# Bare weight codes, features on the partitions, and a rotation shared by ScalarE, GpSimd and VectorE

**Trace summary.** The page is one execution under the profiler, slowest core; times in us unless marked ns, Lnnn a source line. Parts: engine busy times, 40 slices in busy tenths (PEclk is TensorE's granted clock), DMA queues, the critical chain, the costliest instruction groups (busy, mean ns, idle before and its releaser), DMA issues.

```text
span 1927.2 us, 26815 instructions
## 1 busy us (share of the span) xinstructions
PE 1769.6 (92%) x10344; PEld 1210.9 (63%) x10344; DVE 1049.8 (54%) x1691; ACT 805.4 (42%) x1665; POOL 574.5 (30%) x465
## 2 busy tenths in 40 slices
PE   5788899899899899899899899898899999999998
PEld 4676686686677677677677668667677434344443
DVE  6235445535535535544544544546555797968941
ACT  2015405504514513523532541543001486858874
POOL 2335424524533533532532542544100100000300
PEclk9989999999999999999999999999899999989999
DMA  4001201100200200110110111020400220304001
GB/s 146 33 1 39 72 1 39 55 17 28 66 17 12 72 28 12 55 44 11 57 44 1 55 39 53 12 96 16 75 1 1 51 35 17 63 2 68 23 2 44
DMA packets 35563, 72.30 MB, mean 38 GB/s; under 512 B 6768, under 2 KB 10096, under 8 KB 35440
## 3 DMA queue, kind: packets, MB, share of 16 engines
q1 hardware_dynamic: 35440, 70.60, 13.1%
HBM read 55.63 MB, written 2.10 MB: 30 GB/s over the span
## 4 chain that ended last, share of the span: by engine, by line
PE 80%; DVE 8%; ACT 6%; issue 3%; DMA 1%; POOL 1%; SPq 0%; ACTq 0%; DVEq 0%
PE big L231 11%; PE big L233 10%; PE big L232 10%; PE cb L1438 9%; PE cb L1630 7%; PE tb L1614 5%; PE tb L1425 5%; PE cb L231 4%; PE cb L233 4%; PE cb L232 4%; PE big L1529 3%; ACT prob L1069 3%; DVE nmax L775 2%; PE cb L1614 1%; DVE st_w L657 1%
## 5 line engine op out<-in xcount | busy, mean ns | idle before, releaser
L1234 POOL TENSOR_TENSOR prob<-prob,prec 128x640 f32<-128x640 f32 (+7 forms) x256 | 292.9, 1148 | 434.7 <-DVE prec L748 432.9
L930 DVE TENSOR_REDUCE mpart<-big 128x2 f32<-128x1024 f32 x256 | 310.6, 1225 | 69.5 <-PE big L1529 68.1
L1438 PE MATMUL cb<-pT,v 128*128 128x512 f32 (+3 forms) x768 | 308.7, 488 | 0.9
L1183 ACT ACTIVATE prob<-tb 128x512 f32<-128x512 f32 x409 | 228.4, 598 | 81.5 <-PE tb L1614 67.6
L1069 ACT ACTIVATE prob<-big,nmax 128x640 f32<-128x640 f32 (+7 forms) x256 | 188.8, 740 | 145.6 <-DVE nmax L775 144.7
L775 DVE TENSOR_REDUCE nmax<-big 128x1 f32<-128x640 f32 (+7 forms) x256 | 192.1, 753 | 63.3 <-PE big L1413 59.6
L231 PE MATMUL big<-kT_hi,qT_hi 128*128 128x512 f32 (+3 forms) x384 | 187.8, 489 | 34.7 <-ACT prob L1069 33.3
L1425 PE MATMUL tb<-ident,prob 128*128 128x128 f32 x1152 | 190.5, 276 | 31.4 <-DVE pT L789 31.4
L231 PE MATMUL big<-w_hi,xnT_hi 128*128 128x512 f32 (+1 forms) x512 | 174.4, 341 | 10.3 <-POOL wo_lo L1208 9.5
L1529 PE MATMUL big<-kst,qst 48*128 48x512 f32 x512 | 179.0, 458 | 3.9 <-DVE mpart L930 3.6
L1425 PEld LDWEIGHTS tb<-ident,prob 128*128 128x128 f32 x1152 | 131.9, 141 | 79.8 <-ACT pT L1078 43.7
(11 more groups left out here) (232 smaller groups left out, 3225.5 us busy)
## 6 DMA issues: line engine op xcount, KB each, us to landing
st_codes<-in_qkv_codes SPq DMA_DIRECT2D x32, 384.0 KB, 3.1
st_scales<-in_qkv_scales SPq DMA_DIRECT2D x32, 384.0 KB, 3.8
st_codes<-in_o_codes SPq DMA_DIRECT2D x32, 256.0 KB, 2.6
st_scales<-in_o_scales SPq DMA_DIRECT2D x32, 256.0 KB, 3.4
qst<-comp_hi SPq DMA_DIRECT2D x64, 64.0 KB, 2.4
kst<-comp_hi SPq DMA_DIRECT2D x64, 64.0 KB, 2.4
x<-in_x SPq DMA_DIRECT2D x4, 512.0 KB, 5.5
wqk_f<-in_wqk SPq DMA_DIRECT2D x4, 512.0 KB, 4.6
```

The source lines that it names most:

```text
L930: V.tensor_reduce(mpart[:, m % 2, 2 * p:2 * p + 2, i, kc:kc + 1], bank[:].rearrange("p (h n) -> p h n", h=2), AXX, ALU.max, negate=True).t ...
L1234: G.tensor_tensor(p, p, prec[:, k:k + 1].to_broadcast([P, n]), ALU.mult).then_inc(S["norm_done"], 1)
L1438: T.matmul(cb[u % 2][:, lo:], v0[:, j], pT[:, n % NPT, lo:], start=j == 0, stop=j == CH * (c + 1) - 1).then_inc(S["step_done"], 1)
```

**Timings so far.**

- time, median of 3 runs: 1923.71 us (1922.58 to 1926.59)
- the profiled execution: 1929.15 us, span 1927.2 us, granted clock 0.987
- busy: PE, DVE, ACT, POOL: 1769.6 (92%), 1049.8 (54%), 805.4 (42%), 574.5 (30%) us
- chain that ended last: PE 80%, DVE 8%, ACT 6%, issue 3%, DMA 1%, POOL 1%
- one period of a group (602.3 to 752.9 us): split of the low parts of the q, k, v weights, GpSimd: 4 of 128x768, 1819 ns each
- the same period: ScalarE copy of 128x512 to the high part of a query head: 599 ns each
- the same period: normalisation of probabilities, GpSimd, longest form (128x1024): 1894 ns each
- from 1300 us on (layer two), PE busy: 186.46 of 200.00 us, then 410.89 of 427.00 us

**Computes.**

```python
def _dequant(codes, scales):
    w = codes.astype(jnp.float32) - 8.0
    return w * jnp.repeat(scales, GS, axis=0)      # GS = 128

def _rope(x):
    ...
    re = xe * cos - xo * sin
    ro = xo * cos + xe * sin
    return jnp.stack([re, ro], axis=-1).reshape(x.shape)

q = _rope(heads(hidden_states @ _dequant(q_codes, q_scales)))
k = _rope(heads(hidden_states @ _dequant(k_codes, k_scales)))
v = heads(hidden_states @ _dequant(v_codes, v_scales))
...
scores = jnp.einsum('bhqd,bhkd->bhqk', q, k) * scale + mask[None, None]
attn = jax.nn.softmax(scores, axis=-1)
out = jnp.einsum('bhqk,bhkd->bhqd', attn, v)
return out @ _dequant(o_codes, o_scales)
```

**Change tried.** Queries and keys are projected with features on the partitions: bare codes (code minus 8, exact in the rounded format, one part) are the stationary operand, the high and the low part of the input the moving one, two passes of 512 columns for each of the four blocks of input rows. A scale is then one number per partition: ScalarE scales the first of four partial products out of PSUM, VectorE adds the three others. ScalarE copies the two halves of the result crosswise, GpSimd multiplies by cosines and by sines and adds. The result already lies as the transposes left it, so these go. Values are projected for two groups at once. The list is now one for all groups, laid out by a table of places; projections and score rows take turns in the two big buffers. VectorE copies every fourth turned step, before every third; there are 5 buffers for them, before 6. Host code lays out codes, scales and tables to match.

```diff
-            def dequantise(used, width):
-                V.scalar_tensor_tensor(st_w[:, :width], st_codes[:, :width], -8.0, st_scales[:, :width],
-                                       ALU.add, ALU.mult).then_inc(S["st_deq"], 1)
+            def dequantise(n):
+                if piece[0] == "c":
+                    V.tensor_scalar(wc[:, c % 3].rearrange("p k n -> p (k n)"), st_codes[:], -8.0, None, ALU.add
+                                    ).then_inc(S["st_deq"], 1)
+                    return
...
-            def project(g):
-                for t in range(NT):
-                    three(ps[:, :QC], [(h, l, w_hi[:, k, :QC], w_lo[:, k, :QC]) for k, (h, l) in enumerate(xnT(t))])
-                    three(ps[:, QC:GC], [(h, l, w_hi[:, k, QC:], w_lo[:, k, QC:]) for k, (h, l) in enumerate(xnT(t))]
-                          ).then_inc(S["proj_done"], 1)
+                elif what == "P":
+                    g, s, b, half = a
+                    slot_free(pe, step)
+                    for k in range(2 * half, 2 * half + 2):
+                        bank = ps[:, k % 2 * HID:(k % 2 + 1) * HID]
+                        T.matmul(bank, w[:, k], xnT_hi[:, k, cols], start=True, stop=False)
+                        ins = T.matmul(bank, w[:, k], xnT_lo[:, k, cols], start=False, stop=True)
+                    ins.then_inc(S["proj_done"], 1)
+                if what == "V":
+                    three(slot(step)[:, :2 * HD], [(h, l, wv0_hi[:, k], wv0_lo[:, k]) for k, (h, l) in enumerate(xnT(t))]
+                          ).then_inc(S["values_done"], 1)
...
-                    V.tensor_tensor(rot1[:].rearrange("p (h i) -> p h i", i=HALF),
-                                    ps[:, :RC].rearrange("p (h i) -> p h i", i=HALF), cs, ALU.mult)
-                    V.scalar_tensor_tensor(r2[:, :, 0], src[:, :, 1], -1.0, sn, ALU.mult, ALU.mult)
-                    V.tensor_tensor(r2[:, :, 1], src[:, :, 0], sn, ALU.mult).then_inc(S["rot_mul"], 1)
+                elif what == "A":                                   # VectorE
+                    for k in range(2 * half, 2 * half + 2):
+                        if k == 0:
+                            continue
+                        if k > 1:
+                            dve.wait_ge(S["part_added"], 3 * u + k - 1)
+                        V.scalar_tensor_tensor(part[:, u % 2], ps[:, k % 2 * HID:(k % 2 + 1) * HID], channel_scales(g, s, k),
+                                               part[:, u % 2], ALU.mult, ALU.add).then_inc(S["part_added"], 1)
...
+                elif what == "A":                                   # ScalarE
+                    if not half:
+                        A.activation(part[:, u % 2], slot(("P", *a))[:, :HID], ACT.Copy, scale=channel_scales(g, s, 0)
+                                     ).then_inc(S["part_first"], 1)
+                elif what == "D":
+                    act.wait_ge(S["part_added"], 3 * u + 3)
+                    if u:
+                        act.wait_ge(S["rot_done"], u)
+                    A.activation(crossed[:HALF], part[HALF:, u % 2], ACT.Copy)
+                    A.activation(crossed[HALF:], part[:HALF, u % 2], ACT.Copy).then_inc(S["crossed_done"], 1)
...
-            def rotate(g):
-                for t in range(NT):
-                    G.tensor_tensor(rot[:, t], rot1[:], rot2[:], ALU.add).then_inc(S["rot_added"], 1)
+                if what == "R":
+                    pool.wait_ge(S["part_added"], 3 * u + 3)
+                    G.tensor_tensor(rotated(s, b), part[:, u % 2], cos[:, cols], ALU.mult).then_inc(S["cos_done"], 1)
+                    pool.wait_ge(S["crossed_done"], u + 1)
+                    G.tensor_tensor(crossed[:], crossed[:], sin[:, cols], ALU.mult).then_inc(S["sin_done"], 1)
+                    pool.wait_ge(S["sin_done"], u + 1)
+                    G.tensor_tensor(rotated(s, b), rotated(s, b), crossed[:], ALU.add).then_inc(S["rot_done"], 1)
...
-                        for i in range(CH):
-                            ins = T.transpose(qk_bank[m][:, i * P:(i + 1) * P],
-                                              rot[:, b * CH + i, s * HD:(s + 1) * HD], ident[:])
-                        ins.then_inc(S["qk_turned"], 1)
...
+        def slot_free(engine, step):
+            n = item_index[step]
+            last = items[n - 2]
+            if last[0] == "S":
+                engine.wait_ge(S["exp_done"], NS * last[1] + s_index[last[2:]] + 1)
+            elif last[0] == "V":
+                engine.wait_ge(S["v_hi_done"], NT * last[1] + last[2] + 1)
+            else:
+                engine.wait_ge(S["part_added"], 3 * unit_index[last[1:4]] + (3 if last[4] else 1))
...
+                for n in range(STEPS):
+                    place_step(NT + n, "T", g, h, c, j)
+                for n in range(NS):
+                    place_step(ROWS_AT[n], "S", g, *divmod(n, NT))
+                for n, unit in enumerate(units):
+                    for half in range(2):
+                        place_step(PARTS_AT[2 * n + half], "P", *unit, half)
+                        place_step(SUMS_AT[2 * n + half], "A", *unit, half)
+                    place_step(CROSSED_AT[n], "D", *unit)
+                    place_step(ROTATED_AT[n], "R", *unit)
+                for n, (s, b) in enumerate(turned_units):
+                    place_step(SPLIT_AT[n], "C", g, s, b)
```

More of the change, by code:

```diff
@@ L244, in first_bank @@
             return big[w // 2][:, HID:]
-        mix, order = [], []
+        start, layer = [], []
+        s_index, t_index, item_index = {}, {}, {}
+        unit_index, turn_index = {}, {}
+        staged = []
         out_tiles = [*range(CH, NT), *range(CH)]
-        s_index, t_index = {}, {}
-        def schedule():
[L256 to L285, removed]
@@ L287, in build_program, with add @@
-        schedule()
-        def later_softmax(steps):
+        raw_place = {RF: 0, 0: 1, 1: 2}
+        columns = [RF, *range(RF)]
+        def add(into, *step):
+            what = step[0]
+            if what == "S" and step[1] == 0:
+                s_index[step[2:]] = len(s_index)
+            if what in ("S", "P", "V"):
+                item_index[step] = len(item_index)
+            if what == "P" and step[4] == 0:
+                unit_index[step[1:4]] = len(unit_index)
+            if what == "C":
+                turn_index[step[1:]] = len(turn_index)
+            if what == "T" and step[1] == 0:
+                t_index[step[2:]] = len(t_index)
+            if what == "W":
+                step = ("W", len(staged))
+                staged.append(latest[-1])
+            into.append(step)
@@ L291, in later_softmax @@
             held, late = [], []
-            for step in steps:
+            for step in program:
+                while held and step in item_index and item_index[held[0]] < item_index[step] - 1:
+                    late.append(held.pop(0))
                 if step[0] == "S":
@@ L295, in later_softmax @@
                     continue
+                if step[0] == "T" and step[4] == 0:
+                    late += held
+                    held = []
                 late.append(step)
-                if step[0] in "QTO":
+                if step[0] in ("T", "O"):
                     late += held
@@ L484, in pair_rows @@
             return slice(64 * (h % 2), 64 * (h % 2) + rows)
[L487 to L495, removed]
         block = ctx.enter_context(nc.Block())
@@ L515, in _, with stage @@
                 sp.dma_start(dst, src).then_inc(S["ffn0_loaded"], 16)
-            for dst, src in ((mask_f, d["mask"]), (cos[:], d["cos"]), (sin[:], d["sin"])):
+            for dst, src in ((mask_f, d["mask"]), (cos[:], d["cos"]), (sin[:], d["sin"]), (qk_scales[:], d["qk_scales"])):
                 sp.dma_start(dst, src).then_inc(S["const_loaded"], 16)
[L519 to L541, removed]
+            def stage(n):
+                kind, g, i = staged[n]
+                if n:
+                    sp.wait_ge(S["st_deq"], n)
+                if kind == "c":
+                    sp.dma_start(st_codes[:], d["qk_codes"][g, columns.index(i)]).then_inc(S["st_loaded"], 16)
+                    return
+                sp.dma_start(st_codes[:], d[kind + "_codes"][g, i]).then_inc(S["st_loaded"], 16)
+                sp.dma_start(st_scales[:], d[kind + "_scales"][g, i].partition_broadcast(P)).then_inc(S["st_loaded"], 16)
+            late = piece_index["o", KVH - 1, 2] + 1
+            for n in range(late):
+                stage(n)
+            sp.wait_ge(S["qk_lo"], UNITS)
             sp.dma_start(wr_f[:], d["wr"].rearrange("(k p) n -> p k n", p=P)).then_inc(S["wr_loaded"], 16)
@@ L552, in _ @@
             sp.dma_start(bv[:], d["bv"].partition_broadcast(P)).then_inc(S["bias_loaded"], 16)
-            group(KVH - 1, True)
+            for n in range(late, len(staged)):
+                stage(n)
             sp.wait_ge(S["step_done"], STEPS * KVH)
@@ L804, in _, with reciprocal @@
-            project_out_of_psum(0)
```

(196 more changed lines are left out.)

568 lines of the change are left out of this document (263 added, 305 removed).

**Effect.** New time over old: 0.9269, so faster.

The changed kernel takes 1785.99 us (median of four runs, 1781.22 to 1790.08), the kernel before 1925.03 us beside it. The ratio is 0.9269, 95% interval 0.9248 to 0.929, so 7.3% or 139 us less. The profiled execution took 1781.22 us and its span is 1779.4 us, at a mean granted clock of 0.988 (before: 0.987).

What follows compares the result with a forecast made beforehand. TensorE was taken to bound the first attention's eight groups. Removed work 13.9 us plus seam 4 less new waits 1.5 gave about 16.4 us a period, eight times 131: 1923.7 - 131 = 1792 us, range 1735 to 1862.

Steps and rivals of the forecast that it cites:

- TensorE bounds the groups and the others have room: First attention's eight groups: TensorE busy 139.64 of 150.6 us a period; afterwards VectorE, ScalarE, GpSimd some 77, 74, 81 of near 134.
- The 77 for VectorE: VectorE's forecast busy time per period, with 30 sums from PSUM adding 20.7 us against 14.3 of rotation removed.
- the removed work comes off in full: Per group, 9.5 us of projection columns and 4.4 us of 40 transposes leave TensorE: 13.9 us off each period.
- The seam ahead of the projection: Gap in TensorE's chain, 683.48 to 688.70 us, behind GpSimd's last weight split; interleaving should mostly remove it, 4 us.
- The 1.5 us a period for new waits: Charge for waits from the denser order, as two score buffers now carry projections too: 1.5 us a period.
- Eight times the period: Whole gain taken as eight group periods, each about 16.4 us shorter: 131 us off 1923.7.
- The strongest way to slower: GpSimd's in-order rotations delay normalisations over 2 us per head half, plus score buffers' waits: periods 152 us, 1935 us; slower 0.10.
- The stretch behind the groups: The part of the kernel after the eight groups of the first attention was forecast to stay as it was.

**Why the prediction was right, and where its terms were off.**

The forecast was 1792 us, a gain of 131; measured were 1786 and 139. It was put together as eight periods of 16.4 us: 13.9 of removed TensorE work, 4 of a closed seam, less 1.5 for new waits.

The main cause is the TensorE work that the change takes away, the third pass of the query and key projection and the transposes of the rotated tiles. With just these two put back into the new kernel it took 1875.2 us, 89 of the 139 us. The other 50 stay when TensorE has exactly its old work. They are waits of TensorE that went: it was idle for 157.6 us before, and for 100.3 with its old work in the new kernel.

- That TensorE bounds the groups and the others have room: right. It was busy for 92% of the span before and 94% after. The three helpers were forecast at 77, 74 and 81 us of a period and measured at 82, 75 and 85, of 132.9. The 77 for VectorE was an error of addition: 73.5, and 20.7 more for sums, less 14.3 for rotation, are 79.9.
- That the removed work comes off in full, 13.9 us a period: mis-sized. Put back, it lengthened the average period from 132.9 to 144.1 us, 11.2 us. The step took every TensorE microsecond as one of the end; four fifths were. Of the 2.5 us that are missing (13.7 us were put back), 1.2 fell into waits: TensorE's idle time in a period went from 5.5 to 4.3 us. The other 1.3 are not seen as idle time, and what became of them is open.
- The seam ahead of the projection, 4 us: misread. The forecast took the distance between two TensorE pieces in the chain of waits of the kernel before, 683.48 and 688.70 us, for lost time. The chain has TensorE there until 684.25 us, and runs over other engines behind it, while TensorE worked on. Its own records (start us, us) show it idle for 1.32 us:

```profile
685.57 1.81 PE L1438 MATMUL cb<-pT,v 128*128 128x384 f32 x6
688.70 0.50 PE L231 MATMUL big<-w_hi,xnT_hi 128*128 128x512 f32 x1 [1.32 <-POOL wo_lo L1208]
```

- What came in place of that seam: with TensorE's old work in the new kernel a period is 144.1 us against 150.8 before, 6.7 us less, where the forecast had 2.5 net of new waits. Only 1.3 of the 6.7 are the seam. 3.9 are TensorE's waits for VectorE's copies of transposed probabilities, and 1.5 the waits of the removed transposes for a free bank; the forecast had neither. Whether the copies' waits went by the new list or by VectorE's smaller share of these copies was not tried alone.
- The 1.5 us a period for new waits: too small. With sums, crossing and rotation all narrowed to 8 columns a period lost a further 4.1 us, of which 2.0 were idle time of TensorE (5.5 us before that, 3.5 after).
- So the sum was right partly by luck. The removed work was put 2.7 us too high and the waits 4.2 too low, and the period came out as 17.9 us less for 16.4.
- Eight times the period: too simple at both ends. The stretch ahead of the second group lost 44.9 us and the last group gained 3.1, together 41.8 where two periods were put at 32.8. Of the 44.9, 30.8 are TensorE work (223.3 us busy before, 192.5 after). That is more than two periods of removed work, as four of the first group's ten units moved from a block ahead of it to within the groups, and their work now reaches into the last one (104.8 us busy before, 109.0 after). The other 14.1 us are idle time (50.7 us before, 36.6 after). The wait for the gates, 10.0 us, went, as the value projection now fills it, though that has a wait of 4.5 us itself. With the value projection put behind the dense product and the first units in a block behind that, the new kernel lost 28 us, all in this stretch. That is more than the 14.1, as such a block also waits for its own crossing and rotation; TensorE was idle there for 60.1 us.
- The strongest way to slower, GpSimd's in-order rotations holding up the normalisations: it didn't happen. With the rotation narrowed to 8 columns GpSimd lost 33 us of work in a period, and the period changed by 0.1 us. Beside the rotations of full width GpSimd still waited 53.7 us in two periods for VectorE's reciprocals, without which it can't normalise.

The stretch behind the groups stayed, as forecast (+1.0 us).

**What to carry to other kernels.**

When one engine is busy for over 90% of a stretch, the columns taken from it are a good first term. Here some 80% of them came off the end. Look next for the waits of that engine, since a reordering made for another reason can close these too; and take their size from the engine's own idle time, not from the distance between two of its pieces in the chain of waits, which was 5.2 us where the idle time was 1.3. Put the removed work back as work on which nothing waits: it tells the price of the work from that of all else in one run. Work moved to helpers with room is not free by that alone: sums, copies and rotation cost 4 us a period together, while GpSimd's 33 us of rotation cost nothing that could be measured.

**What the runs showed of the hardware.**

An operation of VectorE with both inputs in SBUF grew while GpSimd was busy. The low part of the keys (128x512) took 0.692 us before, with one input in PSUM; after the change both are in SBUF. The kernel after, and then the run with GpSimd's rotation narrowed, groups by form (500 to 765 us in each, two periods):

```profile
L875 DVE TENSOR_TENSOR kT_lo<-raw,kT_hi 128x512 fp32r<-128x512 f32 x4 | 4.2, 1057 | 0.5 <-ACT kT_hi L1192 0.5
```

```profile
L875 DVE TENSOR_TENSOR kT_lo<-raw,kT_hi 128x512 fp32r<-128x512 f32 x4 | 2.8, 688 | 2.1 <-ACT kT_hi L1192 2.1
```

It is 1057 ns beside wide rotations and 688 without; the sums, whose big operand is in PSUM, took 749 and 750 ns. The Trainium skill says in "SBUF — State Buffer", section "SBUF: two separate sides", that VectorE and GpSimd share a pair of ports as an exclusive lock, which a VectorE operation with two SBUF inputs takes against a GpSimd operation that reads SBUF. These rows agree. GpSimd's side fits as well, though no run separates it: its normalisation of 128x512 took 1043 ns before and 1244 after. The conversion of the codes (int32 to fp32r, 128x512), with one input in SBUF, grew too: 1077 ns beside wide rotations and 789 without.

A ScalarE copy out of SBUF costs the same for 64 partitions as for 128: the crossing copies (64x512) took 630 ns, the copies to the high part of the output weights (128x512) 632. Crossing halves in two copies therefore pays the whole price twice.

The granted clock of TensorE fell to 0.50 (1.2 GHz) in the run with the old order in front, once TensorE had been busy for only 5.96 of 10 us and then for none of 5 (120 to 135 us); it was back at 1.00 from 145 us on, after a stretch of 5 us with 4.22 busy. Products of 512 columns started 0.43 us apart behind the gap and 0.23 us apart at 1.00 (start us, us, in that run):

```profile
141.01 0.63 PE L228 MATMUL big<-kT_hi,qT_hi 128*128 128x512 f32 x1
141.43 0.63 PE L229 MATMUL big<-kT_lo,qT_hi 128*128 128x512 f32 x1
...
146.87 0.39 PE L229 MATMUL big<-kT_lo,qT_hi 128*128 128x512 f32 x1
147.10 0.40 PE L230 MATMUL big<-kT_hi,qT_lo 128*128 128x512 f32 x1
```

So this gap cost more than its length.
